# Reordering VectorE and ScalarE in a cross-attention stage, and a rounded rank in a top-k stage

## The chip, the cores and the metric

The kernel runs on one core of a Trainium2 chip as one program. The metric is device time in microseconds, the median of several executions; the profile is one further execution, taken by the hardware profiler. Engines are TensorE (PE in the rows; PEld is its weight load), VectorE (DVE), ScalarE (ACT), GpSimd (POOL) and SyncE (SP), which issues the DMAs. Each engine runs its own list of instructions in order, and the lists meet at semaphores that are written out by hand.

## What is computed

Three stages; x is 32 batches of 100 rows of 512, the context 32 batches of 361 rows of 512, all in float32.

```python
# stage one: cross attention, 16 query heads on 4 key heads of 128
n = layernorm(x)
q = rmsnorm(n @ Wq + bq) * qn_w;  k = rmsnorm(ctx @ Wk + bk) * kn_w;  v = ctx @ Wv + bv
x = x + softmax(q @ k.T / sqrt(128) + mask) @ v @ Wo
# stage two: ternary weights, top 204 of 2048 hidden values of each row
z = layernorm(x) @ ternary(W_syn).T + b_syn
h = where(z >= 204th largest of z, relu(z), 0)
x = x + layernorm(layernorm(x) + h @ ternary(W_out).T + b_out) * gamma + beta
# stage three: a quantised cross attention, then eight summed 512 x 512 maps
```

## The kernel before

`phase_a` is stage one. Four batches (GB) make a group; eight groups run, the first seven in a hardware loop (part 1), the last behind it (part 2), with a prologue (part 0). In a group TensorE first makes the 16 query heads ("q", L773); ScalarE evicts each of them (`evict_query`, L339) and squares it (`square_query`, L345), which frees the PSUM bank; the heads' roots and reciprocals follow. Heads 0 and 1 of the next group ("qn") are made at the end of a group, between the output projections ("oT", L877), and in the kernel before they are evicted there too, ahead of the loop's turn.

Then come the four batches, j = 0 to 3, each with four steps i = 0 to 3, one for each key head. A step on TensorE is: scores matmuls "S" of three tiles (L828), some work of other steps, transposes "T" of the probabilities (L853; first two tiles, later the third), and a step later the product with the values "PV" (L864). Between S and T stand VectorE's masking (`scores`, L607), ScalarE's exponents with their sums (`exponent`, L385), and VectorE's `normalise`: a reciprocal (L618) and three scalings (L621). A fourth tile holds the leftover rows of all heads ("R", "TR", `normalise_left`, `evict_left` L537).

The work that fills the room between S and T is the next batch's context: its transposes "cT", keys "K" and values "V" (both L809; a name with an a is the first half), and the transposes "kT" of the finished keys (L819). The order of all of it on TensorE is written out in `order_a`, which the change leaves as it is. For the keys VectorE adds a bias (`evict_key`, L507), ScalarE squares (`square_key`, L322), VectorE sums (`key_sum`, L513); after the third block of rows ScalarE takes the root (`key_root`, L326), VectorE the reciprocal (`key_inverse`, L517), and GpSimd scales the keys (`scale_keys`, L289, three instructions). "kT" of head 0 waits for these (kn_set). Square root and exponent need different tables on ScalarE; an ACT_TABLE_LOAD stands wherever the function's table changes. `evict_pv` (L577) copies a PV result, `evict_probs` (L531 and L330) a transposed tile.

The layer norm of the next group's x: `norm_stats` (L480) and its aggregates (L484), ScalarE's `ln_root` (L355), `norm_inverse` (L489), four `norm_apply` (L494), which the transposes "xTn" (L762) need behind part of the first output projection.

`phase_b` is stage two, 25 tiles of 128 rows. For each, six tries (`evaluate`, L1114) count the values above a guess by the sum of signs; `extract` then takes the eight largest values below the last guess (L1251, L1255) and picks the one whose rank the count gives (L1257). `verify` counts again, and `check` has a fallback under an `If`: it finds the 204th value by repeated MAX8, 26 times, for a tile in which any row failed. A value that equals the guess has sign 0, so the sum is odd and the rank a half-integer.

Of the kernel before, what the change touches and what calls it, by code (L numbers as in the profile page):

```python
# [6 lines left out]
ALU = mybir.AluOpType  # L7
ACT = mybir.ActivationFunctionType
# [106 lines left out]
def phase_a(nc, x, ctx, mask, Wq, bq, Wk, bk, Wv, bv, Wo, qn_w, kn_w, x1):  # L115
    with ExitStack() as st:
# [71 lines left out]
        def pj_wait(eng, part, g, key, after):  # L188

            n = place(part, key)  # L190
            eng.wait_ge(pj_free[n % 2], (n // 2 if part == 0 else g * (pjn.period // 2) + n // 2) + 1 + after)
# [111 lines left out]
        def _(act):  # L303
# [24 lines left out]
            def evict_probs(part, g, j, i, t):  # L328
                act.wait_ge(t_full[0], tn[0].at(part, g, ("T", j, i, t)) + 1)
                nc.scalar.copy(pT[:, i, :, t * P:(t + 1) * P], tb[0][0:EW, 0:EN * P].rearrange("p (c s) -> p c s", c=EN)).then_inc(t_free[0], 1)  # L330
# [4 lines left out]

            def evict_query(part, g, h):
                key = ("q", h) if h >= 2 else ("qn", h)
                act.wait_ge(pj_full, pjn.at(part, g, key) + 1)
                nc.scalar.activation(qo_head(h), pj_bank(part, key)[:, 0:GT].rearrange("p (j s) -> p j s", j=GB), ACT.Identity,  # L339
                                     bias=bqw[:, h:h + 1], scale=qw[:, 0:1])  # L340

            def square_query(part, g, h):

                key = ("q", h) if h >= 2 else ("qn", h)
                nc.scalar.activation(sq[:, h % 4, :], pj_bank(part, key)[:, 0:GT], ACT.Square, bias=bq_c[:, h:h + 1]).then_inc(pj_freed(part, key), 1)  # L345
                pj_wait(act, part, g, key, 1)
                act.sem_inc(sq_set, 1)
# [20 lines left out]
            act.wait_ge(qw_set, 2)  # L368
            for h in range(2):
                evict_query(0, 0, h)  # L370
                square_query(0, 0, h)

            def body(part, g):
                for h in range(2, NH):
                    evict_query(part, g, h)
                    if h % 4 == 0:
                        query_root(part, g, h // 4 - 1)
                    square_query(part, g, h)
                for j in range(GB):
# [18 lines left out]
                    def squares(e):  # L398
                        if ahead:
                            square_key(n, e)  # L400
# [30 lines left out]
                    for t in range(TILES_A):  # L431
                        exponent(2, t)
                    squares(1)
                    evict_probs(part, g, j, 2, 0)
                    evict_probs(part, g, j, 2, 2)
                    squares(2)

                    if ahead:
                        key_root(n)
                    if part == 1 and j == GB - 2:  # L440
                        ln_root(g + 2)
                    for t in range(TILES_A):
                        exponent(3, t)
                    evict_probs(part, g, j, 3, 0)
# [4 lines left out]
                if part == 1:  # L449
                    evict_x(1, g, 0)  # L450
                    evict_x(1, g, 2)
                    for h in range(2):
                        evict_query(1, g, h)
                        square_query(1, g, h)

# [3 lines left out]
        def _(dve):  # L459
# [15 lines left out]

            def norm_stats(n):

                dve.wait_ge(x_ld, n * 16)
                for j in range(GB):
                    last = nc.vector.bn_stats(stats[:, j, :], x_in[:, j, :])  # L480
                last.then_inc(stats_set, 1)
                hold(dve, stats_set, n, passed)
                for j in range(GB):
                    last = nc.vector.bn_aggr(mv[:, j, :], stats[:, j, :])  # L484
                last.then_inc(mv_set, 1)
# [56 lines left out]

            norm_stats(1)
            norm_inverse(1)
# [17 lines left out]
            def body(part, g):  # L562
# [36 lines left out]
                for j in range(GB):  # L599
# [42 lines left out]
                    if j == 0:  # L642
# [12 lines left out]
                        for t in range(TILES_A):  # L655
                            scores(1, t)
                        normalise_left()
                        key_sum(0)
                        evict_left(part, g, j)
                        evict_pv(j, 0)  # L660
                        normalise(1)
                        evict_probs(part, g, j, 1, 1)
                        key(1)
                    else:
# [11 lines left out]
                        evict_value(part, g, j, 2, j % 2)  # L676
                        evict_left(part, g, j)
                        for t in range(TILES_A):
                            scores(1, t)
                        evict_pv(j, 0)  # L680
                        normalise(1)
                        evict_probs(part, g, j, 1, 1)
                        key(0)
                    if more:
                        norm_inverse(g + 2)
                        norm_apply(0)

                    for t in range(TILES_A):
                        scores(2, t)
                    if j:  # L690
                        key_sum(0)
                        evict_pv(j, 1)
                        key(1)
                        normalise(2)
                        evict_probs(part, g, j, 2, 1)
                        key_sum(1)
                    else:
                        key_sum(1)
                        evict_pv(j, 1)
                        normalise(2)  # L700
                        evict_probs(part, g, j, 2, 1)
                    if more:
                        norm_apply(1)
                    key(2)
                    key_sum(2)

                    if part == 1 and j == GB - 2:
                        norm_stats(g + 2)
                    for t in range(TILES_A):
                        scores(3, t)  # L710
                    if ahead:
                        key_inverse(n)
                    evict_pv(j, 2)
                    normalise(3)
                    evict_probs(part, g, j, 3, 1)
                    if ahead:
                        evict_value(part, g, j + 1, 0, (j + 1) % 2)
                    if more:
                        norm_apply(2)
                    if ahead:  # L720
                        evict_keys(part, g, j + 1, 1)
                        evict_keys(part, g, j + 1, 3)
                    if more:
                        evict_value(part, g, j + 1, 1, (j + 1) % 2)
                        norm_apply(3)
                if part == 1:
# [193 lines left out]
def phase_b(nc, x1, W_syn, b_syn, W_out, b_out, gamma, beta, x2):  # L920
# [7 lines left out]
    with ExitStack() as st:  # L928
# [234 lines left out]
        def _(dve):  # L1163
            nc.vector.memset(ln_eps[:], LN_EPS).then_inc(const, 1)
            for n in range(WINDOW):
                nc.vector.memset(rank8[:, n:n + 1], n + 1.0).then_inc(thr_set, 1)
            dve.sem_inc(ob_free, 1)
# [75 lines left out]
            def extract(t, k, more_z):  # L1243
# [3 lines left out]
                link(nc.vector.tensor_scalar(cut[:], nt[:], -1.0, None, ALU.mult))  # L1247
                link(nc.vector.tensor_scalar(idx[:], esum[:], -0.5, TOPK - N / 2, ALU.mult, ALU.add), wait=False)
                if more_z:
                    first_try(t + 1)  # L1250
                link(nc.vector.scalar_tensor_tensor(below[:], z[k], cut[:], z[k], ALU.is_lt, ALU.mult), wait=False)  # L1251
                if more_z:
# [1040 lines left out]
```

## Time and profile before

| | us |
|---|---|
| median of 3 executions (4500.38 to 4503.49) | 4501.56 |
| the profiled execution | 4502.53 |
| its span, first to last instruction | 4500.7 |
| TensorE busy in the span | 4154.1 (92%) |
| VectorE busy | 2495.7 (55%) |
| ScalarE busy | 1937.9 (43%) |
| GpSimd busy | 361.0 (8%) |
| stage one | 0 to 2397.2 |
| mean granted clock of TensorE | 0.976 |

Times in the rows are in us from the span's start. A busy TensorE is not a TensorE at its peak; a granted clock of 1.00 is 2.4 GHz, 0.50 is 1.2 GHz. In the timeline equal instructions of one engine that follow each other are one row with their count, and the idle time of the engine ahead of a row stands in brackets with what ended it. A float32 matmul stands as two instructions. The timeline rows below are of group 4, which runs from 1237 to 1534 us; the other groups of the loop repeat it closely.

### The profile page before, as it was taken

Reading aid. Unit: us, or ns where it says so; the run is one execution under the profiler, and the core shown is the slowest. Engines: PE = TensorE matmul, PEld = TensorE weight load, DVE = VectorE, ACT = ScalarE, POOL = GpSimd, SP = SyncE. Lnnn points to the kernel's source line nnn. Section 1 sums busy time; section 2 is a strip of 40 time slices with the busy share of each in tenths; the row PEclk is TensorE's granted clock in tenths of the full one; section 3 lists DMA queues with packets and bytes.
Section 4 is the critical chain, followed back from the end, with each engine's and each line's share of the span. In section 5 each row is a group of like instructions: output and inputs, shape, how many; then the busy total and the mean of one; then the engine's idle time right before and its main releaser. Section 6 shows DMA issues by size and latency. Waiting matters only on the chain. (4 is left out here: it accounts for less than half of the span.)

```text
span 4500.7 us, 63429 instructions
## 1 busy us (share of the span) xinstructions
PE 4154.1 (92%) x19532; PEld 2280.7 (51%) x19532; DVE 2495.7 (55%) x6163; ACT 1937.9 (43%) x4141; POOL 361.0 (8%) x289
## 2 busy tenths in 40 slices
PE   7999999999999999999995899997799999999998
PEld 3554554545544545455453344443455555555554
DVE  3534525525345254353543788885566666666665
ACT  3324324324243243342433767664354555554554
POOL 0000000000000000000001021122300000000000
PEclk9999999999999999999997899998899999999999
DMA  5003021030120310301203001011401111101110
GB/s 151 15 29 83 14 78 40 7 111 14 38 80 7 88 31 16 101 14 49 55 1 108 19 28 35 28 35 43 136 26 34 33 34 34 32 26 34 33 34 9
DMA packets 153520, 201.06 MB, mean 45 GB/s; under 512 B 8074, under 2 KB 77322, under 8 KB 152673
## 3 DMA queue, kind: packets, MB, share of 16 engines
q1 hardware_dynamic: 153313, 198.51, 15.0%
q8 instruction: 104, 1.70, 0.2%
q14 instruction: 103, 0.84, 0.1%
HBM read 178.83 MB, written 19.66 MB: 44 GB/s over the span
## 5 line engine op out<-in xcount | busy, mean ns | idle before, releaser
L773 PE MATMUL a_pj<-a_xT,a_wqo 128*128 128x400 f32 x1024 | 362.3, 505 | 12.7 <-issue 6.6
L809 PE MATMUL a_pj<-a_wv,a_cT 128*121 128x512 f32 x768 | 371.7, 608 | 0.0
L1436 PE MATMUL b_o<-b_w_out,b_hT 128*128 128x512 f32 x800 | 351.3, 597 | 20.7 <-DVE b_y L1308 20.7
L809 PE MATMUL a_pj<-a_wk,a_cT 128*121 128x512 f32 x768 | 354.9, 597 | 5.7 <-DMA a_kw<-in_L_xattn_kn_w_dram 5.7
L2160 PE MATMUL c_pj<-c_wvT,c_cT 128*121 128x512 f32 x768 | 352.2, 595 | 0.0
L877 PE MATMUL a_pj<-a_qo,a_wqo 128*128 128x400 f32 x1024 | 350.0, 500 | 0.7 <-DVE a_qo L577 0.7
L2157 PE MATMUL c_pj<-c_cT,c_wkT 128*128 128x361 f32 x1024 | 346.3, 476 | 0.0
L330 ACT COPY a_pT<-a_tb 121x384 f32<-121x384 f32 x256 | 122.4, 478 | 494.1 <-PE a_tb L853 494.1
L1114 ACT ACTIVATE b_sgn<-b_w_raw,b_nt 128x2048 bf16<-128x2048 f32 x150 | 299.9, 1999 | 52.3 <-DVE b_nt L1241 35.0
L853 PEld LDWEIGHTS a_tb<-a_ident,a_p 128*121 128x121 f32 x1248 | 170.8, 187 | 271.7 <-DVE a_p L621 178.6
L853 PE MATMUL a_tb<-a_ident,a_p 128*121 128x128 f32 x1248 | 192.2, 284 | 121.7 <-DVE a_p L621 120.6
L1774 ACT ACTIVATE c_p<-c_p,c_low 100x361 f32<-100x361 f32 x512 | 301.4, 592 | 5.0 <-DVE c_low L2025 4.6
L2025 DVE CUSTOM_DVE_ANT_0 c_p<-c_sc,c_mask 100x361 f32<-100x361 f32 x512 | 253.8, 529 | 70.0 <-PE c_sc L2193 69.9
L339 ACT ACTIVATE a_qo<-a_pj,a_bqw,a_qw 128x400 f32<-128x400 f32 x128 | 87.5, 684 | 468.0 <-PE a_pj L773 466.8
L864 PE MATMUL a_av<-a_pT,a_v 121*128 121x400 f32 x768 | 280.0, 500 | 5.1 <-DVE a_pT L537 5.1
L773 PEld LDWEIGHTS a_pj<-a_xT,a_wqo 128*128 128x128 f32 x1024 | 188.4, 190 | 177.2 <-issue 48.8
L289 POOL TENSOR_TENSOR a_kb<-a_kb,a_k_ss 121x512 f32<-121x512 f32 x96 | 97.1, 1039 | 2210.4 <-DVE a_k_ss L517 2210.4
L877 PEld LDWEIGHTS a_pj<-a_qo,a_wqo 128*128 128x128 f32 x1024 | 192.0, 190 | 142.5 <-DVE a_qo L577 2.5
L828 PE MATMUL a_sc<-a_kn,a_qo 128*128 128x361 f32 x768 | 261.3, 470 | 0.0
L385 ACT ACTIVATE a_p<-a_p,a_low 128x361 f32<-128x361 f32 x384 | 227.5, 593 | 65.3 <-DVE a_low L607 64.8
L1436 PEld LDWEIGHTS b_o<-b_w_out,b_hT 128*128 128x128 f32 x800 | 150.6, 191 | 206.6 <-issue 180.3
L607 DVE CUSTOM_DVE_ANT_0 a_p<-a_sc,a_mask 128x361 f32<-128x361 f32 x384 | 199.4, 531 | 96.9 <-PE a_sc L828 85.9
(266 smaller groups left out, 6592.7 us busy)
## 6 DMA issues: line engine op xcount, KB each, us to landing
a_wqo<-in_L_xattn_Wq_dram SPq DMA_DIRECT2D x32, 1024.0 KB, 5.2
a_wqo<-in_L_xattn_Wo_dram SPq DMA_DIRECT2D x32, 1024.0 KB, 5.6
a_c_in<-in_ctx_dram SPq DMA_DIRECT2D x32, 484.0 KB
c_c_in<-in_ctx_dram SPq DMA_DIRECT2D x32, 484.0 KB
c_f_in<-in_L_ffn_factors_dram SPq DMA_DIRECT2D x8, 1024.0 KB, 5.5
a_c_in<-in_ctx_dram SPq DMA_DIRECT2D x32, 238.0 KB
c_c_in<-in_ctx_dram SPq DMA_DIRECT2D x32, 238.0 KB
a_x_in<-in_x_dram SPq DMA_DIRECT2D x8, 800.0 KB
```

The source lines that it names most:

```text
L773: last = nc.tensor.matmul(pj_bank(part, u)[:, 0:GT], wq_set(h // 4)[:, c, h % 4 * HD:(h % 4 + 1) * HD], xT[:, c, :], start=c == 0, stop=c ...
L809: last = nc.tensor.matmul(out, cT[:, jn % 2, c, e * EW:(e + 1) * EW], w[:, c, :], start=c == 0, stop=c == DC - 1)
L828: nc.tensor.matmul(sc[t][:, 0:E], qo_rows(j, slice(i * HPK * S + t * P, i * HPK * S + (t + 1) * P)), kn[:, j % 2, i, :], start=True, stop= ...
L853: last = nc.tensor.transpose(tb[b][0:EW, e * P:(e + 1) * P], p[:, t, e * EW:(e + 1) * EW], ident[:])
L864: last = nc.tensor.matmul(av[:, 0:HPK * S], v[:, j % 2, e, i * HD:(i + 1) * HD], pT[:, i, e, :], start=e == 0, stop=e == EN - 1)
L877: last = nc.tensor.matmul(pj_bank(part, ("oT", c))[:, 0:GT], wo_set(c)[:, h, :], qo_head(h), start=h == 0, stop=h == NH - 1)
L1114: nc.scalar.activation(sgn[:], z[k], ACT.Sign, bias=nt[:, 0:1], accum_out=esum[:]).then_inc(e_set, 1)
L1436: mm = nc.tensor.matmul(ob[:], hT[:, m, :], w_out[:, m, :], start=m == 0, stop=m == NC_ - 1)
L1774: nc.scalar.activation(p[:, i % 2, r, 0:E], p[:, i % 2, r, 0:E], ACT.Exp, bias=low[:, i % 2, r:r + 1], scale=-1.0, accum_out=tot[:, k, h:h ...
L2025: nc.vector.tensor_tensor_reduce(p[:, i % 2, r, 0:E], sc[r][0:S, 0:E], msk[:, k, :], -1.0, BIG, ALU.add, ALU.min, low[:, i % 2, r:r + 1]). ...
L2157: last = nc.tensor.matmul(out[:, 0:E], wkT[:, c, i * P:(i + 1) * P], cT[:, kc, c, 0:E], start=c == 0, stop=c == DC - 1)
L2160: last = nc.tensor.matmul(out[0:EW, :], cT[:, kc, c, i * EW:(i + 1) * EW], wvT[:, c, :], start=c == 0, stop=c == DC - 1)
```

## The change

Stage one, on VectorE: `normalise` moves ahead of `evict_pv` in every step but step 0, in j 1 to 3 at step 2 also ahead of the second key's bias, at step 3 ahead of `key_inverse`. In j 0 `evict_left` moves ahead of the first key sum. The layer norm's four statistics and aggregates leave j 2 and are spread over j 3, and its reciprocal and applications go to the end of j 3. On ScalarE: `key_root` (and `ln_root`, now in j 3) moves behind step 3's exponents; in j 1 to 3 the second key's square moves behind one copy; heads 0 and 1 of the queries are evicted at the head of the loop's body instead of at its end. Stage two: the rank is rounded to a whole number by adding MAGIC (12582912), with a term that moves half-integers up, the eight ranks have MAGIC added, and a value equal to the cut counts as below it.

```diff
@@ ScalarE
-            for h in range(2):
-                evict_query(0, 0, h)
-                square_query(0, 0, h)
             def body(part, g):
-                for h in range(2, NH):
-                    evict_query(part, g, h)
-                    if h % 4 == 0:
+                for h in range(NH):
+                    evict_query(g, h)
+                    if h and h % 4 == 0:
                         query_root(part, g, h // 4 - 1)
-                    square_query(part, g, h)
+                    square_query(g, h)
...
                     for t in range(TILES_A):
                         exponent(2, t)
-                    squares(1)
+                    if j == 0:
+                        squares(1)
                     evict_probs(part, g, j, 2, 0)
+                    if j:
+                        squares(1)
                     evict_probs(part, g, j, 2, 2)
                     squares(2)
+                    for t in range(TILES_A):
+                        exponent(3, t)
                     if ahead:
                         key_root(n)
-                    if part == 1 and j == GB - 2:
+                    if part == 1 and j == GB - 1:
                         ln_root(g + 2)
-                    for t in range(TILES_A):
-                        exponent(3, t)
                     evict_probs(part, g, j, 3, 0)
...
                     evict_x(1, g, 2)
-                    for h in range(2):
-                        evict_query(1, g, h)
-                        square_query(1, g, h)
@@ VectorE, j 0
                         normalise_left()
+                        evict_left(part, g, j)
                         key_sum(0)
-                        evict_left(part, g, j)
+                        normalise(1)
                         evict_pv(j, 0)
-                        normalise(1)
@@ VectorE, j 1 to 3
                         evict_left(part, g, j)
+                        if more:
+                            norm_stats(g + 2, 2, 3)
                         for t in range(TILES_A):
                             scores(1, t)
+                        normalise(1)
                         evict_pv(j, 0)
-                        normalise(1)
                         evict_probs(part, g, j, 1, 1)
                         key(0)
                     if more:
-                        norm_inverse(g + 2)
-                        norm_apply(0)
+                        norm_stats(g + 2, 0)
                     for t in range(TILES_A):
                         scores(2, t)
                     if j:
                         key_sum(0)
+                        normalise(2)
                         evict_pv(j, 1)
+                        evict_probs(part, g, j, 2, 1)
                         key(1)
-                        normalise(2)
-                        evict_probs(part, g, j, 2, 1)
                         key_sum(1)
                     else:
                         key_sum(1)
+                        normalise(2)
                         evict_pv(j, 1)
-                        normalise(2)
                         evict_probs(part, g, j, 2, 1)
                     if more:
-                        norm_apply(1)
+                        norm_stats(g + 2, 1)
+                        norm_moments(g + 2, 3 * g + 4)
                     key(2)
                     key_sum(2)
-                    if part == 1 and j == GB - 2:
-                        norm_stats(g + 2)
                     for t in range(TILES_A):
                         scores(3, t)
+                    normalise(3)
                     if ahead:
                         key_inverse(n)
                     evict_pv(j, 2)
-                    normalise(3)
                     evict_probs(part, g, j, 3, 1)
...
-                    if more:
-                        norm_apply(2)
...
                         evict_value(part, g, j + 1, 1, (j + 1) % 2)
-                        norm_apply(3)
+                        norm_inverse(g + 2)
+                        norm_apply(*range(GB))
@@ stage two, VectorE
-                nc.vector.memset(rank8[:, n:n + 1], n + 1.0).then_inc(thr_set, 1)
+                nc.vector.memset(rank8[:, n:n + 1], n + 1.0 + MAGIC).then_inc(thr_set, 1)
...
-                link(nc.vector.tensor_scalar(idx[:], esum[:], -0.5, TOPK - N / 2, ALU.mult, ALU.add), wait=False)
+                link(nc.vector.tensor_scalar(idx[:], esum[:], -0.5 - 0.25 / (N - 2 * AIM), TOPK - N / 2 + MAGIC, ALU.mult, ALU.add), wait=False)
...
-                link(nc.vector.scalar_tensor_tensor(below[:], z[k], cut[:], z[k], ALU.is_lt, ALU.mult), wait=False)
+                link(nc.vector.scalar_tensor_tensor(below[:], z[k], cut[:], z[k], ALU.is_le, ALU.mult), wait=False)
```

`norm_stats` now takes the batches whose statistics it makes, `norm_moments` is the second half of the old `norm_stats` (a wait and four aggregates), and `query_place` works out bank and count of a head for both places in which it is made. `more` is true in j 3 of part 1, `ahead` wherever a next batch's context is made.

## Rows read from the trace of the kernel before

**Rows 1.** Windows: us; each engine's busy us (instructions); granted clock; DMA share, GB/s.
```profile
0.00:2397.20 2397.20, 2230.07 (x8160) 1211.77 (x8160) 1049.11 (x2526) 803.04 (x1742) 98.89 (x108) 0.99 0.17 48
```

**Rows 2.** TensorE's waits in stage one: us in total, times, longest.
```profile
PE a_tb L853 <- DVE a_p L621: 120.6, 73, 4.5
...
PE a_pj L773 <- ACT a_sq L345: 5.4, 6, 1.3
```

**Rows 3.** Timeline (start, us, instruction, idle before), j 1, step 1, no stall.
```profile
1350.44 1.88 PE L809 MATMUL a_pj<-a_wk,a_cT 128*121 128x512 f32 x4
...
1352.81 3.60 PE L809 MATMUL a_pj<-a_wk,a_cT 128*121 128x512 f32 x8
```

**Rows 4.** The same, j 1, step 2, with a stall.
```profile
1359.83 0.19 ACT L385 ACTIVATION_READ_ACCUMULATOR a_p<-a_p,a_low 128x1 f32 x1
...
1360.41 1.88 PE L809 MATMUL a_pj<-a_wk,a_cT 128*121 128x512 f32 x4
...
1363.25 0.18 DVE L618 RECIPROCAL a_inv<-a_tot 128x3 f32<-128x3 f32 x1 [0.22 <-DVE a_kb L507]
...
1363.92 0.92 PE L853 MATMUL a_tb<-a_ident,a_p 128*121 128x128 f32 x6 [1.63 <-DVE a_p L621]
...
1364.68 1.88 PE L809 MATMUL a_pj<-a_wk,a_cT 128*121 128x512 f32 x4
```

**Rows 5.** The same, j 0, step 1.
```profile
1309.02 0.57 DVE L577 COPY a_qo<-a_av 128x400 f32<-128x400 f32 x1 [2.53 <-PE a_av L864]
...
1310.18 0.92 PE L853 MATMUL a_tb<-a_ident,a_p 128*121 128x128 f32 x6 [1.19 <-DVE a_p L621]
```

**Rows 6.** The same, group 7, j 3, step 1.
```profile
2332.83 0.92 PE L853 MATMUL a_tb<-a_ident,a_p 128*121 128x128 f32 x6 [1.20 <-DVE a_p L621]
```

**Rows 7.** The same, j 2, step 3.
```profile
1417.28 2.46 DVE L480 BATCH_NORM_STATS2 a_stats<-a_x_in 100x6 f32<-100x512 f32 x4
...
1419.89 0.62 DVE L484 BATCH_NORM_AGGREGATE a_mv<-a_stats 100x2 f32<-100x6 f32 x4
...
1425.58 1.64 PE L853 MATMUL a_tb<-a_ident,a_p 128*121 128x128 f32 x6 [4.50 <-DVE a_p L621]
...
1430.26 0.79 PE L819 MATMUL a_tb<-a_ident,a_kb 121*128 121x121 f32 x6
```

**Rows 8.** Windows of TensorE alone, around that stall: us, busy, granted clock.
```profile
1423.30:1430.00 6.70, 4.42 (x10) 0.50 0.00 1
```

**Rows 9.** Timeline, j 1, step 3.
```profile
1368.44 1.99 PE L828 MATMUL a_sc<-a_kn,a_qo 128*128 128x361 f32 x6
...
1369.74 1.28 ACT L326 ACT_TABLE_LOAD   x1
...
1370.36 0.53 DVE L607 CUSTOM_DVE_ANT_0 a_p<-a_sc,a_mask 128x361 f32<-128x361 f32 x1
...
1371.04 0.30 ACT L326 ACTIVATE a_k_ss<-a_k_ss,a_k_eps 121x12 f32<-121x12 f32 x1
...
1371.71 0.22 DVE L517 RECIPROCAL a_k_ss<-a_k_ss 121x12 f32<-121x12 f32 x1
...
1372.02 3.03 POOL L289 TENSOR_TENSOR a_kb<-a_kb,a_k_ss 121x512 f32<-121x512 f32 x3 [43.89 <-DVE a_k_ss L517]
...
1372.65 0.60 ACT L385 ACTIVATE a_p<-a_p,a_low 128x361 f32<-128x361 f32 x1
...
1374.53 0.18 DVE L618 RECIPROCAL a_inv<-a_tot 128x3 f32<-128x3 f32 x1 [1.48 <-ACT a_p L385]
...
1375.31 0.92 PE L853 MATMUL a_tb<-a_ident,a_p 128*121 128x128 f32 x6 [1.15 <-DVE a_p L621]
...
1377.78 0.79 PE L819 MATMUL a_tb<-a_ident,a_kb 121*128 121x121 f32 x6
```

**Rows 10.** Timeline of ScalarE, j 2, step 0.
```profile
1388.97 0.60 ACT L391 ACTIVATE a_p<-a_p,a_low 128x361 f32<-128x361 f32 x1 [3.38 <-DVE a_low L613]
```

**Rows 11.** Groups by line: line, operation, count, busy us, mean ns, idle before.
```profile
L1255 DVE MAX8 b_top<-b_below 128x8 f32<-128x2048 f32 x25 | 57.3, 2291 | 0.2 <-DVE b_below L1251 0.2
```

More of the change, by code:

```diff
@@ L334, in evict_x, with query_place, evict_query, square_query @@
                 nc.scalar.copy(xT[:, :, j * S:(j + 1) * S], tb[0][:, 0:DC * S].rearrange("p (c s) -> p c s", c=DC)).then_inc(t_free[0], 1)
[L336 to L339, printed above, removed]
+            def query_place(g, h):
+                n = pjn.index[1][("qn", h)] - pjn.period if h < 2 else pjn.index[1][("q", h)]
+                return g * pjn.period + (pjn.lead + n), (pjn.lead + n) % 2, g * (pjn.period // 2) + (pjn.lead + n) // 2
+            def evict_query(g, h):
+                n, b, _ = query_place(g, h)
+                act.wait_ge(pj_full, n + 1)
+                nc.scalar.activation(qo_head(h), pj[b][:, 0:GT].rearrange("p (j s) -> p j s", j=GB), ACT.Identity,
                                      bias=bqw[:, h:h + 1], scale=qw[:, 0:1])
[L342 to L346, printed above, removed]
+            def square_query(g, h):
+                _, b, turn = query_place(g, h)
+                nc.scalar.activation(sq[:, h % 4, :], pj[b][:, 0:GT], ACT.Square, bias=bq_c[:, h:h + 1]).then_inc(pj_free[b], 1)
+                act.wait_ge(pj_free[b], turn + 2)
                 act.sem_inc(sq_set, 1)
@@ L474, in query_weight, with norm_stats, norm_moments @@
                 nc.vector.tensor_scalar(bqw[:], bq_c[:], qw[:, 0:1], None, ALU.mult).then_inc(qw_set, 1)
-            def norm_stats(n):
+            def norm_stats(n, *batches):
                 dve.wait_ge(x_ld, n * 16)
-                for j in range(GB):
+                for j in batches:
                     last = nc.vector.bn_stats(stats[:, j, :], x_in[:, j, :])
                 last.then_inc(stats_set, 1)
-                hold(dve, stats_set, n, passed)
+            def norm_moments(n, made):
+                hold(dve, stats_set, made, passed)
                 for j in range(GB):
@@ L541, in evict_x @@
                 nc.vector.tensor_copy(xT[:, :, j * S:(j + 1) * S], tb[1][:, 0:DC * S].rearrange("p (c s) -> p c s", c=DC)).then_inc(t_free[1], 1)
-            norm_stats(1)
+            norm_stats(1, *range(GB))
+            norm_moments(1, 1)
             norm_inverse(1)
```

## The prediction, made before the changed kernel ran

> **What bounds the kernel now.** I split the span by stage first [rows 1]. Stage one, the first attention, runs from 0 to 2397.20 us, and there TensorE is busy for 2230.07 us at a granted clock of 0.99; 167 us are idle. Stages two and three keep their instructions but for constants and one comparison, so a gain has to come out of those 167 us, or out of a stretch at half clock. Next I asked what TensorE waited for in stage one [rows 2]: the transposes of the probabilities (L853) wait for VectorE's normalisation (L621) 73 times, 120.6 us in sum, the longest 4.5 us. That is the bound that this change can reach. After it comes ScalarE's square of a query head (L345), 5.4 us in 6 waits.
>
> **How much a stall costs.** Contexts are j = 0 to 3 of a group, steps i = 0 to 3 the key heads; there are eight groups. Four instructions of a half key projection, six transposes, then the next projection, stand once without a stall (j 1, step 1) and once with one (j 1, step 2). From projection to projection it is 1352.81 - 1350.44 = 2.37 us without [rows 3] and 1364.68 - 1360.41 = 4.27 us with [rows 4]. The stall is shown as 1.63 us, its price is 1.90: the pipelined start is lost too, 0.27 us. I add 0.27 to each idle time that goes away whole.
>
> **Normalisation ahead of copies, j 1 to 3, step 2.** The exponents end at 1359.83 + 0.19 = 1360.02, but VectorE copies a P V result and then waits to add the bias to a key; only at 1363.25, behind that (L507), comes the reciprocal, and the transposes 0.67 us later [rows 4]. After the change the reciprocal stands right behind the exponents, so the first tile is there at about 1360.05 + 0.67 = 1360.72, while TensorE comes at 1360.41 + 1.88 = 1362.29. The wait goes. What is late next: the key's bias stands behind the copy of the second transposes, some 1.2 us later than now, and its square and sum end at about 1365.7. The next projections, 3.60 us from 2.37 behind 1360.41 [rows 3], end at 1366.4, and only then does VectorE need the third key, so that delay is covered. 21 x 1.90 in groups 0 to 6 and 2 x 1.82 in group 7, where the stall is some 0.08 us shorter: **43.5 us**.
>
> **Step 1 of j 0.** The stall is 1.19 us, and VectorE copies P V for 0.57 us ahead of the normalisation, after idling 2.53 us for it [rows 5]. Key sum and normalisation (some 2 us) now fit into that idle time. 8 x (1.19 + 0.27) = **11.7 us**. Steps 1 of j 1 to 3 have no stall and gain nothing. In group 7 the last context has no key work between scores and transposes; its three stalls of 1.2 us [rows 6] wait for the copy of P V too, and end when the exponents allow, some 1.07 us earlier by the same sum: **3.2 us**.
>
> **Layer norm spread.** In j 2 of seven groups four statistics (2.46 us) and the aggregates (0.62, done at 1420.51) stand ahead of step 3's scores [rows 7]. The transposes wait 4.50 us [rows 7] instead of the 1.15 of other contexts [rows 9], and then run at half clock [rows 8]: from them to the transposes of the keys it is 1430.26 - 1425.58 = 4.68 us [rows 7], against 1377.78 - 1375.31 = 2.47 [rows 9]. That falls to the other contexts' pattern: 3.35 + 2.21 = 5.56 us, seven times, **38.9 us**.
> In j 3 they come back in parts. Two statistics (1.3 us) ahead of step 1's scores: the normalisation there starts 1.1 us earlier than now, since it is ahead of a copy. One ahead of step 2 replaces an application of the same size. The last one and the aggregates, with their hand-over 0.6 + 0.15 + 0.6 = 1.4 us, stand in front of the third key's bias, where VectorE would idle some 0.85 us for TensorE (an estimate from the shifted times above). About 0.57 us, between 0 and 1.4, go down the key chain below: 7 x 0.57 = **4.0 us lost**. The applications at the end of j 3 lie beside output projections and cost nothing.
>
> **Keys' root behind the exponents.** Now ScalarE loads the square root's table (1.28 us), takes the root, loads the exponent's table, and only then starts the exponents [rows 9]. Count from the scores matmul at 1368.44. VectorE's scores begin at 1.92 and take 0.53; without the root the exponents start at 2.49 instead of 4.21, and with their 1.85 us (from 1372.65 to just ahead of 1374.53) end at 4.34. The first normalised tile is there at about 5.0, and TensorE, 1.15 us ahead of now, at 5.6: the stall goes. But the keys are now late. Behind the exponents come the table (to 5.64), the root (to 5.96), the reciprocal on VectorE (to 6.21) and GpSimd's three products, 3.03 us, from 6.30 to 9.33 [rows 9]. The transposes of the keys need them. TensorE would be there at about 7.93; now it starts them at 9.34 [rows 9]. So the wait moves from the probabilities to the keys, 1.3 to 1.5 us of it, and the step gains nothing. No row shows TensorE waiting for GpSimd: the hand-over lies between 0 and the 0.15 us from statistics to aggregates [rows 7]; I take 0.1, as VectorE to GpSimd takes 0.09 [rows 9], with 0.1 more for the lost pipelined start. 9.53 against 9.34: **0.2 us lost** in each of 31 steps, between 0 and 0.4, 6.2 us in all. The exponent's table is now loaded in the next context's step 0, which puts its exponents about 1 us later; ScalarE idles 3.38 us in that step [rows 10], so that is covered.
> The root follows its table within 0.02 us [rows 9]. The Trainium skill (ScalarE: Activation LUTs, "What ACT_TABLE_LOAD costs") adds a drain of about 1.38 us to each load. By that the sum would lose another 43 us.
>
> **ScalarE's loop turned.** At each turn of the group loop TensorE waits for ScalarE's square to free a bank: 5.4 us in 6 turns [rows 2]. With heads 0 and 1 evicted inside the body, ScalarE turns, and loads its table, while TensorE runs the output projections, which stand between in its order. **5.4 us** gained; if ScalarE's turn stayed exposed, 0. TensorE's own turn stays.
>
> **Second stage.** MAX8 stands 25 times, once for each of 25 tiles [rows 11]: the fallback, which would repeat it, ran in none. No hit is there to be saved, and the two constants and the comparison are in instructions that stand there already. **0 us**.
>
> **Sum.** 43.5 + 11.7 + 3.2 + 38.9 + 5.4 - 6.2 - 4.0 = 92.5 us. The profiled execution took 4502.53 us (span 4500.7, so 1.8 us around it), 1 us above the median of 4501.56. 4502.5 - 92.5 = **4410 us**. With the keys' steps at 0 or 0.4 us, the delay in j 3 at 0 or 1.4 and the turn at 0 it is 4400 to 4428.
>
> **Rivals.** *Half clock at the last keys.* In j 3 the wait for the keys is about 1.4 + 0.57 = 2 us. A wait of 1.63 us [rows 4] left the clock whole, one of 4.50 did not [rows 7, 8]; 2 us is nearer to the first, but between them. If it drops there, 2.2 us (as in j 2) to 3.35 (half of the 6.70 us stretch at 0.50) are lost seven times: 15 to 23 us, 4425 to 4433.
> *Half clock at all keys, slower than before.* If all 31 new waits in front of the key transposes bring the half clock at its full price, 31 x 3.35 = 104 us are lost: 4514 us. It decides from 92.5/31 = 3.0 us a step. Against it: waits of 1.63 us, longer than most of these, brought none.
> *A dearer table.* The trace shows the root's table load behind a square. If behind exponents the engine must first run empty, and that takes as long as the load itself, 31 x 1.28 = 40 us more lie on the key chain: 4450. Against it: the gaps of 0.02 us.
> *The change doesn't do what it says.* If the transposes were held by something else than the place of the normalisation, layer norm's share and the turn would be left, less what is lost: 4468, and 4507 if the statistics cost as much in j 3 as they did in j 2. If the rounded rank met no slot, each of 25 tiles would fall back, 26 MAX8 of 2.29 us [rows 11] and more a tile: over 1490 us added.
>
> **How the numbers follow.** The forecast has 0.76; half clock at the last keys 0.12; the dearer table 0.05; half clock at all keys 0.03; a change that does little 0.02; the fallback 0.01; keys not late after all, some 4370, 0.01. The range takes the forecast with its bounds, half clock at j 3 and 5 us at either end for terms that I rounded: 4395 to 4440, leaving out about 0.12. Measurement tells 0.2% (9 us) from no change: faster 0.94, same 0.02, slower 0.04.
>
> **What would show it.** L853's waits for L621 fall from 73 to about 8, some 11 us, all of j 0, step 0. A new wait appears: key transposes (L819) behind GpSimd (L289), 31 times, 1.3 to 1.5 us, and 2 us in j 3. The half-clock stretches in stage one vanish. Stage one ends near 2305. L773's wait for L345 is gone. MAX8 stays at 25. If L819 shows no wait, my key chain was wrong; if a clock of 0.50 shows behind L819, the first rival holds; if L853 still waits in step 2, the forecast falls.

## The result, and the profile after

The kernel after takes 4404.3 us (median of 4 runs, 4401.15 to 4408.44) against 4502.52 (4500.38 to 4506.76) before: a ratio of 0.9781, 95% interval 0.9764 to 0.9798. The median fell by 98.2 us, the profiled execution by 94.1, from 4502.53 to 4408.44. The forecast was 4410, with a range of 4395 to 4440.

The windows of the kernel after, cut at the stages' ends, with the columns of [rows 1]:

```profile
0.00:2299.20 2299.20, 2202.62 (x8160) 1207.28 (x8160) 1032.95 (x2526) 769.45 (x1720) 99.00 (x108) 1.00 0.18 50
2299.20:3041.80 742.60, 621.52 (x2332) 302.51 (x2332) 562.72 (x1232) 477.57 (x599) 141.50 (x106) 0.93 0.12 41
3041.80:4406.60 1364.80, 1308.46 (x9040) 770.80 (x9040) 883.36 (x2405) 659.39 (x1800) 120.70 (x76) 0.97 0.14 41
```

The same windows of stages two and three of the kernel before:

```profile
2397.20:3139.70 742.50, 620.95 (x2332) 302.38 (x2332) 562.45 (x1232) 477.45 (x599) 141.44 (x106) 0.93 0.12 41
3139.70:4500.70 1361.00, 1303.13 (x9040) 766.56 (x9040) 884.17 (x2405) 657.41 (x1800) 120.62 (x75) 0.97 0.14 41
```

Stage one went from 2397.2 to 2299.2 us, 98 us. TensorE's idle time in it fell from 167.1 us [rows 1] to 2299.20 - 2202.62 = 96.6; the other 27 us are busy time: the half clock of seven groups (7 x 2.21 = 15.5) and, for most of the rest, the 0.27 us of pipelined start at each stall that is gone. ScalarE runs 22 instructions fewer (1742 to 1720); more of that below. Stage two stands still. Stage three, which the change does not touch, runs the same 9040 matmuls 3.8 us longer in this one execution, so the profiled execution gained less than stage one did. The median's 98.2 us fit stage one's 98, but only one of its four executions has a trace, and how the others divide is not shown.

What TensorE waits for in stage one of the kernel after (columns as in [rows 2]):

```profile
PE a_tb L823 <- POOL a_kb L289: 45.0, 31, 1.8
...
PE a_tb L857 <- DVE a_p L626: 11.5, 9, 1.4
PE a_pj L777 <- issue: 5.9, 6, 1.1
```

The wait for the normalisation (L857 is the old L853, L626 the old L621) fell from 120.6 us to 11.5, nearly all of it in step 0 of j 0. ScalarE's square is gone from the list. In front of the key transposes stands a wait for GpSimd that was not there, 31 times, 45.0 us.

Timeline of j 1, step 2, the place of [rows 4]:

```profile
1306.27 0.18 DVE L623 RECIPROCAL a_inv<-a_tot 128x3 f32<-128x3 f32 x1 [0.16 <-ACT a_p L387]
...
1306.48 1.05 DVE L626 TENSOR_SCALAR a_p<-a_p,a_inv 128x363 f32<-128x363 f32 x3
1306.64 1.88 PE L813 MATMUL a_pj<-a_wk,a_cT 128*121 128x512 f32 x4
...
1308.36 0.82 PE L857 MATMUL a_tb<-a_ident,a_p 128*121 128x128 f32 x6
...
1309.01 3.60 PE L813 MATMUL a_pj<-a_wk,a_cT 128*121 128x512 f32 x8
```

The reciprocal stands 0.16 us behind the exponents, and the transposes start behind the projection without a wait: 1309.01 - 1306.64 = 2.37 us from projection to projection, the number of the step without a stall [rows 3]. Step 3 of the same context, the place of [rows 9]:

```profile
1312.77 1.99 PE L832 MATMUL a_sc<-a_kn,a_qo 128*128 128x361 f32 x6
...
1315.26 0.60 ACT L387 ACTIVATE a_p<-a_p,a_low 128x361 f32<-128x361 f32 x1 [1.20 <-DVE a_low L612]
...
1317.12 1.28 ACT L326 ACT_TABLE_LOAD   x1
...
1318.42 0.30 ACT L326 ACTIVATE a_k_ss<-a_k_ss,a_k_eps 121x12 f32<-121x12 f32 x1
1318.76 0.23 DVE L521 RECIPROCAL a_k_ss<-a_k_ss 121x12 f32<-121x12 f32 x1 [0.36 <-ACT a_k_ss L326]
...
1319.06 3.04 POOL L289 TENSOR_TENSOR a_kb<-a_kb,a_k_ss 121x512 f32<-121x512 f32 x3 [42.16 <-DVE a_k_ss L521]
...
1322.23 0.84 PE L823 MATMUL a_tb<-a_ident,a_kb 121*128 121x121 f32 x6 [1.37 <-POOL a_kb L289]
```

The exponents now come first, then table, root, reciprocal and products. TensorE stands 1.37 us until GpSimd is done. From the scores to the key transposes it is 1322.23 - 1312.77 = 9.46 us, where 1377.78 - 1368.44 = 9.34 stood before [rows 9]: the wait changed its place, and the step is a little longer.

### The profile page after: what moved, and what is told of

It reads as the page before. It is cut to its first block and busy times, and to the rows that moved or that the text cites. A ratio compares the mean times of both kernels' runs of the same rounds, so it can differ in the third digit from the quotient of the medians.

```text
span 4406.6 us, 63406 instructions
## 1 busy us (share of the span) xinstructions
PE 4132.6 (94%) x19532; PEld 2280.6 (52%) x19532; DVE 2479.0 (56%) x6163; ACT 1906.4 (43%) x4119; POOL 361.2 (8%) x289
## 5 line engine op out<-in xcount | busy, mean ns | idle before, releaser
L813 PE MATMUL a_pj<-a_wv,a_cT 128*121 128x512 f32 x768 | 360.8, 592 | 0.0
L2206 PEld LDWEIGHTS c_tb<-c_ident,c_p 100*121 100x121 f32 x1536 | 194.4, 187 | 107.1 <-issue 68.7
L857 PEld LDWEIGHTS a_tb<-a_ident,a_p 128*121 128x121 f32 x1248 | 172.1, 184 | 139.4 <-issue 103.1
```

The lines of the kernel that those rows point to most:

```text
L813: last = nc.tensor.matmul(out, cT[:, jn % 2, c, e * EW:(e + 1) * EW], w[:, c, :], start=c == 0, stop=c == DC - 1)
L2206: last = nc.tensor.transpose(tb[t][0:EW, e * S:(e + 1) * S], p[:, half_p, r, e * EW:(e + 1) * EW], ident[0:S, 0:S])
```

## The experiments

Theory A is the prediction's: 23 stalls of step 2, 8 of step 1 and the layer norm's seven big ones carry the gain, the turn a little; the root's move swaps a wait on VectorE for one on GpSimd and gains nothing. Rivals: the root's move is what pays (B); the half clock, rather than idle time, decides (C). The parts were run alone, and the root's move was also taken back alone. Most have a single run, so they are compared by the end of stage one in their traces: 2397.2 before, 2299.1 after. That repeats better than the total: with the rounded rank alone, which leaves stage one as it was, it is 2396.0, while stages two and three together take 2100 to 2107 us in the twelve traces. A difference of 1 to 2 us in stage one is therefore no effect by itself. Distances between the scores of one step and of the next repeat still better and show where a gain lies.

### Normalisation alone, in steps 1 and 2

The kernel before with `normalise` ahead of the copies in every step 1 and 2, with what goes with it (`evict_left` ahead of the first key sum in j 0, the second key's square behind one copy in j 1 to 3); keys' root, layer norm and turn stay as before. Step 2 of j 1 to 3:

```diff
                         key_sum(0)
+                        normalise(2)
                         evict_pv(j, 1)
+                        evict_probs(part, g, j, 2, 1)
                         key(1)
-                        normalise(2)
-                        evict_probs(part, g, j, 2, 1)
                         key_sum(1)
```

> The kernel before with the normalisation of steps 1 and 2 ahead of the copies, and nothing else. Theory (the transposes wait only for the place of the normalisation, and the copies made late are covered): each stall of 1.19 and 1.63 us goes with 0.27 more, so 8 x 1.46 + 21 x 1.90 + 2 x 1.82 + 2 x 1.07 in group 7, together about 57 to 59 us; stage one ends at 2338 to 2340 instead of 2397; the waits for the normalisation fall from 73 to about 40, and the 4.5 us stall and its half clock in j 2 stay. Rival (a copy or a key bias made late costs elsewhere what the normalisation gains): stage one ends above 2365, and a new wait stands behind VectorE's copies or at the key transposes.

Stage one ended at 2343.6 us, 53.6 earlier; the total was 4448.67. Waits of TensorE in stage one:

```profile
PE a_tb L856 <- DVE a_p L624: 71.3, 40, 4.5
...
PE a_pj L776 <- ACT a_sq L345: 6.8, 6, 2.0
```

33 of 73 waits are gone, with the prices forecast: medians over groups 1 to 6 of the distance from one step's scores to the next's are shorter by 1.89 us in step 2 of j 1 to 3 and by 1.45 in step 1 of j 0. Step 2 of j 0, which the forecast gave nothing, gains 0.28. The end is some 4 to 6 us later than expected: step 3 of j 2, whose 4.5 us wait stays here, grew by 3.6 us in seven groups, and at one turn a wait of 2.0 us (the longest of L776's) is followed by half clock, as the window shows:

```profile
638.90:642.30 3.40, 3.40 (x7) 1.70 (x6) 0.00 (x0) 0.83 (x2) 0.00 (x0) 0.50 1.03 228
```

### Layer norm alone

The kernel before with the statistics spread over j 3 and reciprocal and applications at its end; ScalarE's `ln_root` moves to j 3 too and stays ahead of the exponents:

```diff
-                    if part == 1 and j == GB - 2:
-                        norm_stats(g + 2)
...
+                            norm_stats(g + 2, 2, 3)
...
+                        norm_stats(g + 2, 0)
...
+                        norm_stats(g + 2, 1)
+                        norm_moments(g + 2, 3 * g + 4)
...
+                        norm_inverse(g + 2)
+                        norm_apply(*range(GB))
```

> The kernel before with the layer norm's statistics spread over j 3 and its applications at the end of j 3, and nothing else. Theory: the 4.50 us stall of j 2 falls to 1.15, its half clock goes, together 5.4 us in seven groups; in j 3 the second root ahead of the exponents costs 0.3 us: stage one ends at about 2361. Rival (the statistics cost as much where they stand now): it stays at 2397, with a stall of about 4 us and a half clock in j 3.

Stage one ended at 2357.9 us, 39.3 earlier (total 4462.64); 38.9 was the term, and step 3 of j 2 is shorter by 38.8 us in the seven groups. The wait list and the window of stage one:

```profile
PE a_tb L855 <- DVE a_p L624: 97.7, 73, 1.6
```

```profile
0.00:2357.90 2357.90, 2213.68 (x8160) 1203.34 (x8160) 1040.10 (x2526) 801.77 (x1742) 99.00 (x108) 1.00 0.17 49
```

Still 73 waits, but the longest is now 1.6 us instead of 4.5. Waits fell by 22.9 us (7 x 3.3) and TensorE's busy time by 16.4 (2230.07 to 2213.68), which is mostly the half clock behind the long wait (7 x 2.21 = 15.5). Both halves of the term, 3.35 and 2.21 a group, hold. So the half clock (C) carries some 15.5 of the change's 98 us, and the other stalls the rest.

### The loop's turn alone

```diff
-            for h in range(2):
-                evict_query(0, 0, h)
-                square_query(0, 0, h)
             def body(part, g):
-                for h in range(2, NH):
+                for h in range(NH):
...
-                    for h in range(2):
-                        evict_query(1, g, h)
-                        square_query(1, g, h)
```

> The kernel before with query heads 0 and 1 evicted at the head of the loop's body, and nothing else. Theory: ScalarE's turn is hidden, and 1.07 us in each of seven groups go, as the two traces show between the last addition and the first scores: stage one ends at about 2390. Rival (the turn only moves to another wait, or the table load at the loop's head is exposed to the first query head): 2397.

Stage one ended at 2389.4 us, 7.8 earlier (total 4498.49). The six turns inside the loop gain 0.9 to 2.0 us each, 8.1 us together; from the loop's last group to the one behind it, which the expectation counted as a seventh, nothing is gained. No wait for the square is left:

```profile
PE a_tb L852 <- DVE a_p L620: 120.6, 73, 4.5
...
PE a_pj L772 <- issue: 5.3, 6, 1.1
```

### The rounded rank alone

The kernel before with stage two's three edits, of which this is the rounding itself:

```diff
-                link(nc.vector.tensor_scalar(idx[:], esum[:], -0.5, TOPK - N / 2, ALU.mult, ALU.add), wait=False)
+                link(nc.vector.tensor_scalar(idx[:], esum[:], -0.5 - 0.25 / (N - 2 * AIM), TOPK - N / 2 + MAGIC, ALU.mult, ALU.add), wait=False)
```

> The kernel before with the rank rounded up on a hit, and nothing else. Theory (no tile fell back before, and no instruction is added): stage two lasts 736.0 us as before, MAX8 stands 25 times, the total is within 6 us of before. Rival (a rank that matches no slot): each such tile repeats MAX8 26 times, 60 us and more a tile.

4501.28 us beside 4500.36 of the kernel before on the same chip. MAX8 of this kernel, in the tile's view, and of the kernel after (times of one in ns):

```profile
L1255 DVE MAX8 b_top<-b_below x25: 2286/2289/2296, 2498.9 to 3104.8; 128x8 f32<-128x2048 f32 x25
```

```profile
L1259 DVE MAX8 b_top<-b_below x25: 2286/2289/2296, 2402.0 to 3008.0; 128x8 f32<-128x2048 f32 x25
```

One for each tile, as before [rows 11]: no fallback, nothing gained, nothing lost on this input.

### The root behind the exponents, alone

The kernel before with the keys' root behind step 3's exponents and, on VectorE, the normalisation of step 3 ahead of the keys' reciprocal and of the copy:

```diff
+                    for t in range(TILES_A):
+                        exponent(3, t)
                     if ahead:
                         key_root(n)
...
-                    for t in range(TILES_A):
-                        exponent(3, t)
@@ VectorE
+                    normalise(3)
                     if ahead:
                         key_inverse(n)
                     evict_pv(j, 2)
-                    normalise(3)
```

> The kernel before with the keys' root behind step 3's exponents and the normalisation of step 3 ahead of the keys' reciprocal, and nothing else. Theory (the wait moves from the probabilities to the keys): L853's waits in step 3 go, 31 waits of the key transposes for GpSimd of 1.3 to 2 us take their place, each step loses 0.16 us; in j 2, where the statistics still stand, the chain to the keys is about 2 us shorter than before. Stage one ends at 2385 to 2390. Rival (taking the root out of the way of the exponents is itself the gain): 31 x 1.42 = 44 us, 2353.

2381.5 us (total 4487.67), 15.6 earlier: less than B wants, more than A. Its waits:

```profile
PE a_tb L853 <- DVE a_p L621: 78.9, 48, 2.7
PE a_tb L819 <- POOL a_kb L289: 38.8, 29, 1.8
```

The swap is there, and by itself it costs 0.16 us a step. Two things pay besides. In j 2 the long wait is cut from 4.5 to 2.7, and step 3 there gains 12.4 us in seven groups, a share of what the layer norm's move gives anyway. And the six turns are 0.9 to 1.4 us shorter, 6.7 us together, though no query head was moved. (The last step of group 7, with no root in it, gains 1.05 us by the normalisation's place.) The table loads of ScalarE show what differs; by line over stage one, for the kernel before and then for this one (times, us in all, ns of one, idle before):

```profile
L385 ACT ACT_TABLE_LOAD x39 | 50.0, 1283 | 0.7
L326 ACT ACT_TABLE_LOAD x31 | 39.8, 1283 | 0.6
...
L351 ACT ACT_TABLE_LOAD x8 | 10.3, 1283 | 0.0
...
L339 ACT ACT_TABLE_LOAD x7 | 9.0, 1283 | 23.1 <-issue 22.9 <-ACT a_sq L345 0.2
...
L355 ACT ACT_TABLE_LOAD x1 | 1.3, 1283 | 11.0 <-DVE a_mv L484 11.0
```

```profile
L385 ACT ACT_TABLE_LOAD x32 | 41.1, 1283 | 0.6
L326 ACT ACT_TABLE_LOAD x31 | 39.8, 1283 | 0.5
...
L355 ACT ACT_TABLE_LOAD x1 | 1.3, 1283 | 10.8 <-DVE a_mv L484 10.8
```

With the root last in j 3, the body ends with the root's table in place. The load at the head of the body (L339) and the one ahead of the queries' root (L351) are gone, and seven of the exponents': 22 of 86 loads. At the turn into group 4 the kernel before has this:

```profile
1239.82 0.59 ACT L345 ACTIVATE a_sq<-a_pj,a_bq 128x400 f32<-128x400 f32 x1
...
1244.04 1.28 ACT L339 ACT_TABLE_LOAD   x1 [3.63 <-issue]
...
1245.34 0.68 ACT L339 ACTIVATE a_qo<-a_pj,a_bqw,a_qw 128x400 f32<-128x400 f32 x1
...
1246.65 0.58 PE L773 MATMUL a_pj<-a_xT,a_wqo 128*128 128x400 f32 x1 [0.49 <-ACT a_sq L345]
```

and this one:

```profile
1232.69 0.58 ACT L345 ACTIVATE a_sq<-a_pj,a_bq 128x400 f32<-128x400 f32 x1
1236.95 0.68 ACT L339 ACTIVATE a_qo<-a_pj,a_bqw,a_qw 128x400 f32<-128x400 f32 x1 [3.67 <-PE a_pj L773]
```

Head 2 is evicted 3.68 us behind the square of head 1 instead of 4.93, about the time of one load earlier, with heads 0 and 1 still ahead of the turn. The kernel after has 64 loads in stage one as well, and its six turns gain 7.3 us together: either part alone gives about as much as both.

The four gains sum to 53.6 + 39.3 + 7.8 + 15.6 = 116.3 us, the whole change gave 98.05. The 18.3 us too many lie where several parts act on one wait: 9.1 us in step 3 of j 2 and 7.9 us from the last step of j 3 to the next group, the turn; 1.0 us is in the start, ahead of the first scores.

### The root taken back

The kernel after with `key_root` (and `ln_root`) ahead of the exponents again, and `key_inverse` and the copy ahead of `normalise(3)`: the diff of the root alone, in reverse.

> The changed kernel with the roots put back ahead of step 3's exponents, and the keys' reciprocal back ahead of the normalisation. Theory (the move gave nothing): the waits of the key transposes for GpSimd go, L853 waits 1.15 us in step 3 again, 31 x 0.16 us are gained and about 1 us is lost in j 3: stage one ends at 2294 to 2297 instead of 2299. Rival (the move carries a part of the gain): 2299 + 44 = 2343.

```profile
PE a_tb L857 <- DVE a_p L626: 52.1, 41, 1.7
```

Stage one ended at 2294.9 us, 4.3 earlier than with the move (total 4404.05). No wait for GpSimd is left and that for the normalisation is back. The last step of j 0 to 2 takes 12.31 us again in every group of the loop, where the kernel after takes 12.47. B falls: the move of the root gains nothing within this change, and costs 4.3 us of stage one, 3.7 of them in these steps; the totals (4404.05 and a median of 4404.3) don't show it.

### Does GpSimd's end decide? Two products of three

The kernel after without the scaling of the third block of key rows, which is part of the computation:

```diff
-                for e in range(EN):
+                for e in range(EN - 1):
                     last = nc.gpsimd.tensor_tensor(kb[:, e, :]...
```

> The changed kernel with two of GpSimd's three products; the third block of key rows stays unscaled, so this part of the computation is left out. Theory (the key transposes wait for the end of GpSimd's 3.03 us): each of the 31 waits shrinks by one product, 1.0 us, to 0.35 us, and to 0.77 in j 3; stage one ends at about 2268. Rival (they wait for the root or its reciprocal, and GpSimd is hidden): 2299.

```profile
PE a_tb L823 <- POOL a_kb L289: 14.0, 31, 0.8
```

Stage one ended at 2267.4 us (total 4375.5). One product less, 1.0 us, takes 1.0 off each of the 31 waits: (45.0 - 14.0) / 31. The waits in front of the key transposes end with GpSimd's chain and nothing else.

### How near is the half clock? One product more, and three

The kernel after with one extra GpSimd product (three in the second kernel) ahead of the real ones, into a buffer that nothing reads:

```diff
+                for m in range(1):
+                    nc.gpsimd.tensor_tensor(spare[:, m, :]..., kb[:, m, :]..., k_ss[:, m, :]..., ALU.mult)
                 for e in range(EN):
```

> The changed kernel with one more product of GpSimd ahead of its three, into a buffer that nothing reads; the output is the same. The waits of the key transposes grow by 1.04 us, to 2.4 us, and to 2.8 in j 3. Theory (waits of this length leave the clock whole): stage one ends at 2299 + 31 x 1.04 = 2331, without half-clock stretches. Rival (the half clock at all keys, already at 2.4 us): 31 x 2.2 to 3.35 us more, 2399 to 2435.

> The changed kernel with three more products of GpSimd ahead of its three, into a buffer that nothing reads; the output is the same. The waits of the key transposes grow by 3.1 us, to 4.5 us, as long as the stall that layer norm made before. Theory (the length of the wait decides, not what makes it): each of the 31 brings a half-clock stretch, 2.2 to 3.35 us more each, stage one ends at 2299 + 97 + 68 to 104 = 2464 to 2500. Rival (the half clock came from something else in that place): 2396, the clock stays whole.

With one more the waits grew by 1.0 us each, to 2.36 (2.78 in j 3):

```profile
PE a_tb L827 <- POOL a_kb L293: 75.9, 31, 2.8
```

But stage one ended at 2375.1 us (total 4482.07): 76 us later than after, not 31. A timeline of one step, and the windows ahead of and behind its wait:

```profile
1071.58 1.47 PE L827 MATMUL a_tb<-a_ident,a_kb 121*128 121x121 f32 x6 [2.37 <-POOL a_kb L293]
1072.84 2.88 PE L817 MATMUL a_pj<-a_wv,a_cT 128*121 128x512 f32 x4
1075.56 0.79 PE L827 MATMUL a_tb<-a_ident,a_kb 121*128 121x121 f32 x6
```

```profile
1064.00:1068.00 4.00, 4.00 (x16) 2.28 (x15) 2.60 (x11) 3.53 (x9) 0.58 (x1) 1.00 0.01 2
1071.40:1074.80 3.40, 3.22 (x9) 2.17 (x10) 0.59 (x1) 0.56 (x1) 0.05 (x1) 0.51 0.00 0
```

Six key transposes take 1.47 us instead of 0.79 to 0.84, four matmuls 2.88 instead of 1.88: a granted clock of 0.51. Such a stretch of 3.4 us stands at 27 of the 31 waits, and each costs 1.5 to 1.7 us (key transposes to the next scores 4.55 to 4.71 us instead of 3.01). 31 x 1.0 + 27 x 1.65 = 76 us: that is the loss. Theory A, with idle time alone (2331), missed it; rival C had the mechanism and too high a price (2399 to 2435). With three more the waits are 4.36 (4.78 in j 3), the stretches 6.8 us at 29 of 31 and their price 2.4 to 2.9; stage one ended at 2480.7 (total 4587.18), in the range expected.

So the kernel after stands beside an edge: none of its 31 waits of 1.29 to 1.79 us brought half clock, and those of 2.28 to 2.78 us did nearly every time. The edge is not sharp, and the length of the wait alone does not settle it: in the kernel with the root alone, the seven waits of 2.7 us in j 2 brought a stretch at 0.50 in four groups (such as 1121.7 to 1125.1 us) and none in three (the clock behind the wait that ends at 1416.03 stays at 1.00). What decides between them no run here shows.

### A faster version: products by head

The transposes of head 0 need only head 0's keys. The kernel after with GpSimd's products cut by head instead of by block of rows, a count for each head, and, for the one wait left on VectorE, `normalise(0)` ahead of `evict_value` in j 0:

```diff
-                for e in range(EN):
-                    last = nc.gpsimd.tensor_tensor(kb[:, e, :]..., k_ss[:, e, :]..., ALU.mult)
-                last.then_inc(kn_set, 1)
+                for h in range(KV):
+                    at = kb[:, :, h * HD:(h + 1) * HD]
+                    nc.gpsimd.tensor_tensor(at, at, k_ss[:, :, h]..., ALU.mult).then_inc(kn_set, 1)
...
+                        normalise(0)
                         evict_value(part, g, j, 2, j % 2)
-                        normalise(0)
...
-                    if i == 0:
-                        pe.wait_ge(kn_set, g * GB + (jn + 1) if part else 1)
+                    pe.wait_ge(kn_set, g * (GB * KV) + (jn * KV + i + 1) if part else i + 1)
```

> The changed kernel with GpSimd's products ordered by key head instead of by block of rows, four instead of three, each head's transposes waiting for its own product; and in j 0 the normalisation of step 0 ahead of the copy of a value block. The same work in all. Theory (only the first head's product is late, TensorE comes to the others later): the waits of the key transposes go, 31 x 1.5 + 7 x 0.4 = 49 us; the wait of 1.39 us in j 0 goes with 0.27, eight times, 13 us: stage one ends at about 2237, the total is about 4342 us. Rival (the wait moves on to the second or third head, or shorter products cost GpSimd more): half of the 49 us, total near 4367.

4338.09 us (median of 5, 4336.89 to 4339.63) against 4502.4 of the kernel before: a ratio of 0.9636, interval 0.9623 to 0.9649. It beats both kernels. Stage one ends at 2234.6 us, 64.5 earlier than after; its waits begin with the first loads of the kernel, and neither GpSimd nor the normalisation is at their head:

```profile
PE a_tb L756 <- DMA a_c_in<-in_ctx_dram: 12.6, 1, 12.6
PE a_pj L776 <- issue: 5.7, 6, 1.2
```

A timeline of j 0, step 3 of it:

```profile
1238.01 1.88 PE L812 MATMUL a_pj<-a_wv,a_cT 128*121 128x512 f32 x4
1238.09 3.20 POOL L290 TENSOR_TENSOR a_kb<-a_kb,a_k_ss 121x384 f32<-121x384 f32 x4 [141.59 <-DVE a_k_ss L520]
...
1239.73 0.79 PE L821 MATMUL a_tb<-a_ident,a_kb 121*128 121x121 f32 x6
```

The four products take 3.20 us where three took 3.04, but TensorE needs only the first, and goes on while the others run. Scores to key transposes are 7.93 us, where the forecast saw TensorE come without a wait. Of the 64.5 us, 13.1 lie in step 0 of j 0 (eight times 1.64), which is `normalise(0)`; 49.8 us lie in the 31 steps with key transposes (1.58 us each in j 0 to 2), and 1.6 us in the start.

## Why the forecast held, and where its steps missed

The terms against what the two traces show. Steps are measured from scores to scores and summed over all groups in which they stand:

| term | forecast us | measured us |
|---|---|---|
| step 2 of j 1 to 3 | 43.5 | 43.3 |
| step 1 of j 0 | 11.7 | 11.6 |
| step 2 of j 0 | 0 | 2.3 (8 x 0.28) |
| group 7, j 3 | 3.2 | 2.9 |
| layer norm out of j 2 | 38.9 | 38.8 |
| the turn | 5.4 | 7.3 |
| keys behind GpSimd | -6.2 | -4.8 |
| statistics in j 3 | -4.0 | -2.9 (7 x 0.42) |
| stage two | 0 | 0 |
| ahead of the first scores | 0 | -0.4 |
| sum | 92.5 | 98.1 |

Steps that hold two terms are divided by the 0.16 us that a key step loses and the 0.42 us that the statistics delay the keys.

**Stall prices.** The rule of the shown stall and 0.27 us more held to 0.01 us in steps 1 and 2, and the normalisation alone gave the same numbers. It was not applied where it belonged in two places. The turn was put at its shown 5.4 us alone; with 0.27 for each of the 6 waits it would have been 7.0, and the six turns gave 7.3. And step 2 of j 0 had a stall so short that I read it as none: it cost the 0.27 all the same.

**The key chain.** The forecast built it from durations and had 1.3 to 1.5 us of wait, 2 in j 3; the trace has 1.36 and 1.78 (1.29 in group 7), and 9.46 us from scores to key transposes where 9.53 was the sum. The gap no row had shown, from GpSimd's end to TensorE, was taken as 0.1 and is 1322.23 - (1319.06 + 3.04) = 0.13; the step lost 0.16 us, not 0.2. Statistics in j 3 delay the keys by 0.42 us, not 0.57.

**The rivals.** Half clock at the last keys did not come: no stretch below full clock stands in stage one of the kernel after but one at its start. A dearer table did not come either. In the rows of step 3 above the load starts at 1317.12, right behind the exponents, and ends at 1318.40; the root starts at 1318.42. The Trainium skill (ScalarE: Activation LUTs, "What ACT_TABLE_LOAD costs") adds a drain of about 1.38 us; here the gap behind the load is 0.02, and the measurement decides. The rival with all keys at half clock was given 0.03 and was nearer than that: its place was right, its edge lies above 1.79 us of wait, and its price in the kernel with one product more is 1.5 to 1.7 us a step, half of the 3.35 that I took from a stretch at a longer wait. One more microsecond on GpSimd, and the change would have gained 22 us instead of 98.

**What was luck.** The gain of the turn came in the end from either of two edits, the moved heads or the table that stays loaded; I had seen only the first. And the change as a whole would have been 4 us faster in stage one without the root's move, which the forecast had at a small loss. The half clock stayed away by little: the forecast's own 2 us of wait in j 3 lay where a wait of 2.04 us brought it at one turn, and the wait came out at 1.78. And the profiled execution's 4408.4 us, so near 4410, are two misses that cancel: stage one gained 5.6 us more than forecast, and stage three ran 3.8 us longer in that execution. By the median, 4404.3, the forecast is 6 us off.

## What to carry to other kernels

Price a stall by comparing the same step with and without it, and count the restart for every stall that goes, also a very short one. When a step moves behind another, build the new chain from durations up to the next consumer: that showed here, ahead of the run, that the wait would go from VectorE to GpSimd. Then look at what the consumer really needs first: cutting the producer's work in the consumer's order (by head) took away 31 waits that the reorderings run here had only moved to another engine.

## What the runs showed of the hardware that was not expected

- A stall of TensorE in front of these float32 transposes costs 0.26 to 0.27 us beyond its shown idle time (1.90 for 1.63, 1.45 for 1.19), even where that time is 0.02 us (0.28).
- At the 31 waits of 1.29 to 1.79 us the granted clock stayed whole; at those of 2.28 to 2.78 us it fell to half for 3.4 us in 27 of 31 places (root alone: at 2.7 us in 4 of 7), and at 2.0 us once, at a turn. At 4.28 to 4.78 us it was mostly 6.8 us. The price was 1.5 to 1.7 us, and 2.4 to 2.9 for the longer stretch.
- Where the body of the group loop ended with the exponents' table, ScalarE loaded another at its head in each turn, 1.28 us. Ending the body with the table that it starts with removed 22 loads and 0.9 to 1.4 us in each of six turns.
